# Graph layer over an 8192 x 8192 adjacency: 8 rows per partition, 4 MB loads, three PSUM buffers

## The diff under test

A partition holds R = 8 neighbouring rows, so there are NB = 8 blocks, and rows of `x` and of the output are moved in runs of 2 KB where they were 1 KB. `adj` is loaded in whole row tiles of 4 MB (32 KB per partition) with one semaphore per slot; the second round (r = 4 to 7 of block 0) is loaded in halves, and the last row tile in five pieces. PSUM is cut into three buffers of 3, 3 and 2 banks, so that a row tile has six pieces of 1536, 1536, 1024, 1536, 1536 and 1024 columns. The transposes use two banks, and the first three pieces of row tile 0 are made between them. The Newton step works on the sum of squares without a variance of its own, and the first square root of ScalarE is run on a constant at the start.

```diff
-    R = 4
+    R = 8
...
-    LAST = [(g * GC, GC) for g in range(NG - 1)] + [(N - GC, GC // 2), (N - GC // 2, GC // 4), (N - GC // 4, GC // 4)]
+    SLOTS = 4
+    BUFS = [(0, 3), (3, 3), (6, 2)]
+    NP = len(BUFS) * N // (BANKS * BANK)
...
+    LAST_LOADS = [(0, HC)] + [piece_columns(u) for u in range(NP // 2, NP - 1)]
+    LAST_LOADS += [(N - 2 * BANK, BANK), (N - BANK, BANK)]
+    LAST = [(*piece_columns(u), 0, u) for u in range(NP // 2)]
+    LAST += [(c, w, i, min(NP // 2 + i - 1, NP - 1)) for i, (c, w) in enumerate(LAST_LOADS) if i > 0]
...
-        adj_rows = sb("adj_rows", [P, R, N], fp32)
+        adj_rows = sb("adj_rows", [P, SLOTS, N], fp32)
...
-        adj_loaded = [[sem(f"adj_loaded{r}_{h}") for h in range(HALVES)] for r in range(R)]
+        adj_loaded = [sem(f"adj_loaded{s}") for s in range(SLOTS)]
...
-            for r in range(R):
-                for half in range(HALVES):
-                    load(0, r, half)
+            for r in range(SLOTS):
+                load(0, r)
+            for r in range(SLOTS, R):
+                slot_used(0, r, NP // 2)
+                load(0, r, 0, HC)
+                slot_used(0, r, NP)
+                load(0, r, HC, N)
             with sp.Fori(1, NB - 1) as b:
                 for r in range(R):
-                    for half in range(HALVES):
-                        slot_free(b, r, half)
-                        load(b, r, half)
+                    slot_used(b, r, NP)
+                    load(b, r)
             for r in range(R - 1):
-                for half in range(HALVES):
-                    slot_free(NB - 1, r, half)
-                    load(NB - 1, r, half)
-            for i, (c, w) in enumerate(LAST):
-                if c % HC == 0:
-                    slot_free(NB - 1, R - 1, c // HC)
-                sp.dma_start(adj_rows[:, R - 1, c:c + w],
+                slot_used(NB - 1, r, NP)
+                load(NB - 1, r)
+            slot_used(NB - 1, R - 1, NP)
+            for i, (c, w) in enumerate(LAST_LOADS):
+                sp.dma_start(adj_rows[:, SLOTS - 1, c:c + w],
                              adj_v[NB - 1, R - 1, :, c:c + w]).then_inc(last_loaded[i], 16)
...
-                for g in range(NG):
-                    if g * GC % HC == 0:
-                        dve.wait_ge(adj_loaded[r][g * GC // HC], b * 16 + 16)
-                    dve.wait_ge(gram_ready, b * GPB + (r * NG + g + 1))
-                    sum_columns(b, r, g * GC, GC, g).then_inc(gram_used, 1)
+            def sum_row_tile(i, k):
+                for u in range(NP):
+                    dve.wait_ge(gram_ready, i * RP + (k * NP + u + 1))
+                    c, w = piece_columns(u)
+                    sum_columns(k, c, w, partial[:, i * SLOTS + k, u:u + 1]).then_inc(gram_used, 1)
...
+            with dve.Fori(1, NI - 1) as i:
+                for k in range(SLOTS):
+                    dve.wait_ge(adj_loaded[k], i * 16 + 32)
+                    sum_row_tile(i, k)
+            for k in range(SLOTS - 1):
+                dve.wait_ge(adj_loaded[k], NI * 16 + 16)
+                sum_row_tile(NI - 1, k)
+            for i, (c, w, load, u) in enumerate(LAST):
+                dve.wait_ge(last_loaded[load], 16)
+                dve.wait_ge(gram_ready, (NT - 1) * NP + u + 1)
+                sum_columns(SLOTS - 1, c, w, last_partial[:, i:i + 1]).then_inc(gram_used, 1)
...
-            def half_free(b, r, g):
-                pe.wait_ge(gram_used, b * GPB + (r * NG + g))
+            def buffer_free(i, m):
+                pe.wait_ge(gram_used, i * RP + (m - 2))
```

More of the change, by code:

```diff
@@ L28, in gnn_layer, with piece_banks, piece_columns @@
     N, D = x.shape
-    R = 4
+    R = 8
     NB = N // (P * R)
-    HALVES = 2
-    HC = N // HALVES
-    GC = 2048
-    BANK = 512
-    GB = GC // BANK
-    NG = N // GC
-    GPB = NG * R
-    LAST = [(g * GC, GC) for g in range(NG - 1)] + [(N - GC, GC // 2), (N - GC // 2, GC // 4), (N - GC // 4, GC // 4)]
+    NT = NB * R
+    SLOTS = 4
+    NI = NT // SLOTS
+    RB = R // SLOTS
+    HC = N // 2
+    BANK = 512
+    BANKS = 8
+    BUFS = [(0, 3), (3, 3), (6, 2)]
+    NP = len(BUFS) * N // (BANKS * BANK)
+    RP = SLOTS * NP
+    def piece_banks(u):
+        return BUFS[u % len(BUFS)]
+    def piece_columns(u):
+        first, n = piece_banks(u)
+        return u // len(BUFS) * BANKS * BANK + first * BANK, n * BANK
     NQ = 4
@@ L43, in gnn_layer @@
     QT = QB * R
+    NU = NT // 4
+    UQ = NU // NQ
     PARTS = 2
-    PB = QB // PARTS
-    PT = PB * R
+    PT = QT // PARTS
+    PU = UQ // PARTS
+    TB = 2
+    LAST_LOADS = [(0, HC)] + [piece_columns(u) for u in range(NP // 2, NP - 1)]
+    LAST_LOADS += [(N - 2 * BANK, BANK), (N - BANK, BANK)]
+    LAST = [(*piece_columns(u), 0, u) for u in range(NP // 2)]
+    LAST += [(c, w, i, min(NP // 2 + i - 1, NP - 1)) for i, (c, w) in enumerate(LAST_LOADS) if i > 0]
     x_v = x.rearrange("(b p r) d -> p b (r d)", p=P, r=R)
@@ L70, in gnn_layer, with sq @@
         newton = sb("newton", [P, NQ, QT], fp32)
+        eps = sb("eps", [P, 2], fp32)
         ident = sb("ident", [P, P], fp32)
-        partial = sb("partial", [P, NB, R, len(LAST)], fp32)
+        partial = sb("partial", [P, NT, NP], fp32)
+        last_partial = sb("last_partial", [P, len(LAST)], fp32)
         unread = sb("unread", [P, len(LAST)], fp32)
         outer = sb("outer", [P, R], fp32)
-        gram = ctx.enter_context(nc.psum_tensor("gram", [P, 2, GC], fp32))
+        gram = ctx.enter_context(nc.psum_tensor("gram", [P, BANKS * BANK], fp32))
+        def sq(q):
+            return gram[:, q % 2 * QT * D:(q % 2 + 1) * QT * D].rearrange("p (t d) -> p t d", d=D)
         def bank(n):
-            return gram[:, 1, n % GB * BANK:(n % GB + 1) * BANK]
-        def sq(q):
-            return gram[:, 0, q % 2 * QT * D:(q % 2 + 1) * QT * D].rearrange("p (t d) -> p t d", d=D)
+            b = BANKS - TB + n % TB
+            return gram[:, b * BANK:(b + 1) * BANK]
         x_loaded = [sem(f"x_loaded{q}") for q in range(NQ)]
-        adj_loaded = [[sem(f"adj_loaded{r}_{h}") for h in range(HALVES)] for r in range(R)]
-        last_loaded = [sem(f"last_loaded{i}") for i in range(len(LAST))]
+        adj_loaded = [sem(f"adj_loaded{s}") for s in range(SLOTS)]
+        last_loaded = [sem(f"last_loaded{i}") for i in range(len(LAST_LOADS))]
         ident_zeroed = sem("ident_zeroed")
         ident_ready = sem("ident_ready")
+        eps_ready = sem("eps_ready")
         dve_step = sem("dve_step")
@@ L93, in gnn_layer @@
         squared = sem("squared")
-        variance = sem("variance")
+        squares_summed = sem("squares_summed")
         std_ready = sem("std_ready")
@@ L113, in _, with load, slot_used @@
         def _(sp):
[L114 to L120, removed]
+            def load(b, r, first=0, end=N):
+                sp.dma_start(adj_rows[:, r % SLOTS, first:end],
+                             adj_v[b, r, :, first:end]).then_inc(adj_loaded[r % SLOTS], 16)
+            def slot_used(b, r, pieces):
+                sp.wait_ge(gram_used, (b * RB + (r // SLOTS - 1)) * RP + (r % SLOTS * NP + pieces))
             for q in range(NQ):
                 sp.dma_start(base[:, q * QB:(q + 1) * QB, :], x_v[:, q * QB:(q + 1) * QB, :]).then_inc(x_loaded[q], 16)
-            for r in range(R):
-                for half in range(HALVES):
-                    load(0, r, half)
+            for r in range(SLOTS):
[5 more added lines that the diff above has]
+                load(0, r, HC, N)
             with sp.Fori(1, NB - 1) as b:
                 for r in range(R):
-                    for half in range(HALVES):
-                        slot_free(b, r, half)
-                        load(b, r, half)
+                    slot_used(b, r, NP)
+                    load(b, r)
             for r in range(R - 1):
-                for half in range(HALVES):
-                    slot_free(NB - 1, r, half)
-                    load(NB - 1, r, half)
-            for i, (c, w) in enumerate(LAST):
-                if c % HC == 0:
-                    slot_free(NB - 1, R - 1, c // HC)
-                sp.dma_start(adj_rows[:, R - 1, c:c + w],
+                slot_used(NB - 1, r, NP)
[3 more added lines that the diff above has]
+                sp.dma_start(adj_rows[:, SLOTS - 1, c:c + w],
                              adj_v[NB - 1, R - 1, :, c:c + w]).then_inc(last_loaded[i], 16)
@@ L176, in centre, with sum_squares @@
                                                in1=x_q, op0=ALU.mult, op1=ALU.subtract).then_inc(centred, 1)
-            def half_variance(q):
+            def sum_squares(q):
                 dve.wait_ge(squared, q + 1)
[L180 to L187, removed]
+                nc.vector.reduce_sum(squares[:, q, :], sq(q), AX.X).then_inc(squares_summed, 1)
             def normalise(q):
                 dve.wait_ge(std_ready, q + 1)
+                dve.wait_ge(squares_summed, q + 1)
                 y, t = rstd[:, q, :], newton[:, q, :]
```

(182 more changed lines are left out.)

11 lines of the change are left out of this document (7 added, 4 removed).

## The program it belongs to

```python
def reference(x, adj, t):
    m = mean(x, axis=-1); v = var(x, axis=-1)
    h = maximum((x - m) / sqrt(v + 1e-5), 0.0)
    Ah = adj @ h
    outer = 0.01 * sum(h * Ah, axis=1, keepdims=True)
    return x + (1.0 - 0.1 * h - outer)
```

## Where the time went without the edit

| what | value |
|---|---|
| time, median of 3 | 650.12 us |
| profiled execution: its span | 649.4 us |
| TensorE busy | 552.2 us (85%) |
| VectorE busy | 608.5 us (94%) |
| ScalarE busy | 138.1 us (21%) |
| DMA, mean over the span | 420 GB/s; 426 to 432 GB/s in the slices between the first and the last two |
| loads on the queue that brings x and adj | 4 of x, 132 of adj (126 of 2 MB) |
| median time from issue to landing of a 2 MB load | 29.1 us |

### One profiled run, no edit

How to read it: one execution, slowest core, us unless ns; L and a number is a source line. 1 busy time by engine, 2 the same in 40 slices (tenths; PEclk the granted TensorE clock), 3 DMA queues, 4 the chain that set the end, 5 groups by cost and what they waited for, 6 DMA issues and landing times.

```text
span 649.4 us, 7119 instructions
## 1 busy us (share of the span) xinstructions
PE 552.2 (85%) x2112; PEld 375.9 (58%) x2112; DVE 608.5 (94%) x569; ACT 138.1 (21%) x410; POOL 14.5 (2%) x14
## 2 busy tenths in 40 slices
PE   0589999999999999999999998888888888888886
PEld 0466666666666666666666666555555565655554
DVE  7989999999999999999999999899899989989988
ACT  3431221122112211221122112212212112112110
POOL 0071000000000000000000000000000000000000
PEclk9899999999999999999999999999999999999999
DMA  8999999999999999999999999999999999999994
GB/s 329 430 430 424 430 428 427 429 431 428 427 430 428 431 428 427 429 429 429 426 432 428 429 430 426 429 431 427 428 431 428 428 429 428 430 430 427 426 425 186
DMA packets 23572, 272.69 MB, mean 420 GB/s; under 512 B 2576, under 2 KB 6672, under 8 KB 7056
## 3 DMA queue, kind: packets, MB, share of 16 engines
q1 hardware_dynamic: 21120, 270.54, 98.0%
q10 hardware_dynamic: 2448, 2.10, 0.9%
HBM read 270.53 MB, written 2.10 MB: 420 GB/s over the span
## 4 chain that ended last, share of the span: by engine, by line
DMA 37%; PE 30%; DVE 18%; issue 13%; DVEq 1%; ACT 0%; SPq 0%
DMA adj_rows<-adj 36%; PE gram L261 29%; DVE adj_rows L224 14%; DVE h L175 1%; DVE total L174 1%; DVE half_var L180 1%; DVEq L224 1%; DVE h L199 1%; PE gram L288 1%; DMA base<-x 1%; DVE hilo L209 1%; ACT hT L321 0%; DVE hilo L208 0%; DVEq L233 0%; DVEq L236 0%
## 5 line engine op out<-in xcount | busy, mean ns | idle before, releaser
L224 DVE SCALAR_TENSOR_TENSOR adj_rows<-adj_rows,gram 128x2048 f32<-128x2048 f32 (+1 forms) x258 | 576.3, 2269 | 33.2 <-DMA adj_rows<-adj 20.0
L261 PE MATMUL gram<-hT,weights 128*128 128x512 f32 x2048 | 540.6, 406 | 68.0 <-DVE adj_rows L224 58.6
L261 PEld LDWEIGHTS gram<-hT,weights 128*128 128x128 f32 x2048 | 365.0, 188 | 243.2 <-DVE adj_rows L224 123.0
L326 ACT CAST weights<-hT 128x128 fp32r (+1 forms) x64 | 26.9, 421 | 379.4 <-PE gram L261 379.4
L347 ACT ACTIVATE unread<-partial 128x4 f32 (+1 forms) x64 | 13.1, 205 | 98.3 <-DVE adj_rows L224 94.8
L288 PE MATMUL gram<-ident,hilo 128*128 128x128 f32 x64 | 12.1, 367 | 24.3 <-DVE hilo L209 24.3
L327 ACT CAST weights<-hT 64x128 fp32r (+1 forms) x64 | 26.9, 420 | 0.7
L328 ACT CAST weights<-hT 64x128 fp32r (+1 forms) x64 | 26.9, 420 | 0.7
L288 PEld LDWEIGHTS gram<-ident,hilo 128*128 128x128 f32 x64 | 11.0, 194 | 25.0 <-issue 17.6
L351 ACT ACTIVATE base<-base,outer (+1 forms) x64 | 22.3, 349 | 7.9 <-ACT unread L347 0.3
L224 DVE DVE_READ_ACCUMULATOR adj_rows<-adj_rows,gram (+1 forms) x258 | 21.3, 83 | 0.0
(11 more groups left out here) (15 smaller groups left out, 8.3 us busy)
## 6 DMA issues: line engine op xcount, KB each, us to landing
adj_rows<-adj SPq DMA_DIRECT2D x126, 2048.0 KB, 29.1
adj_rows<-adj SPq DMA_DIRECT2D x3, 1024.0 KB, 32.4
base<-x SPq DMA_DIRECT2D x4, 512.0 KB, 6.0
out<-base ACTq DMA_DIRECT2D x15, 128.0 KB, 9.2
adj_rows<-adj SPq DMA_DIRECT2D x1, 512.0 KB, 33.2
adj_rows<-adj SPq DMA_DIRECT2D x2, 256.0 KB, 33.0
out<-base ACTq DMA_DIRECT2D x1, 96.0 KB, 4.9
out<-base ACTq DMA_DIRECT2D x1, 32.0 KB, 1.5
```

The source lines that it names most:

```text
L224: return nc.vector.scalar_tensor_tensor(out=a, in0=a, scalar=1.0, in1=gram[:, c // GC % 2, c % GC:c % GC + w], op0=ALU.mult, op1=ALU.mult, ...
L261: ins = nc.tensor.matmul(gram[:, g % 2, k * BANK:(k + 1) * BANK], weights[:, r % 2, s, :], hT[:, c:c + BANK], start=(s == 0), stop=(s == 1))
L326: nc.scalar.copy(weights[:, r % 2, 0, :], rows[:, b, r, :])
```

## A guess before measuring

The prediction took the stream of adj loads to bound the kernel: 650.1 us, plus 4.4 at the tail, less 2.8 in the stream, gives 651.7 us, with a range of 646.8 to 654.8.

## On the chip

About level: a run takes 0.12% less time than it did.

The kernel after takes 649.33 us, the kernel before 649.99 us (medians of 20 runs each). The ratio is 0.9988, with a 95% interval of 0.9983 to 0.9994: by the ratio 0.8 us faster, where 1.7 us slower was forecast. The profiled execution after has a span of 648.4 us; before it was 649.4 us.

The account below looks back on a forecast made before the run.

Parts of the forecast that it names:

- The stream of adj sets the time: Whole kernel: the queue loading adj keeps the 16 DMA engines busy for 98.0% of the span; the same bytes load after.
- Waiting for whole tiles costs 4.4 us at the tail: Tail: the landing at 633.28 us frees a full row tile, 9.0 us of work against 4.57 before, 4.4 us later.
- The stream gains 2.8 us: Stream of loads: 136 loads fall to 76, worth 2.3 us; longer runs for x and adj may give another 0.5 us.
- 38 ns: Price of each load's small closing packet, from the storing queue's 2448 packets at 0.9% of engine time; 60 fewer, 2.3 us.
- The strongest way to be faster: Whole adj stream: longer runs lift 428.5 GB/s to 432, 5 us beside 2.3, ending near 647.2 us; faster by over 0.2%: 0.28.
- The preparation is hidden: Start: first loads take the four slots regardless, so shorter chain, early TensorE pieces and third PSUM buffer give nothing at the end.
- 8 rows per partition: Loads of x: counted only as runs of 2 KB, which with 32 KB runs for adj may give another 0.5 us.
- The best slice of the page before: Profile before: its best slice ran at 432 GB/s, the rate longer runs might give the whole stream, from some 428.5.

## Afterwards

### Why the prediction was wrong

The change made the kernel 0.8 us faster (ratio 0.9988, interval 0.9983 to 0.9994), where 1.7 us slower was forecast. Two large movements nearly cancel. The last landing that VectorE waits for came 5.3 us earlier, mainly because adj comes in packets of 32 KB and in fewer loads; waiting for whole 4 MB tiles made the work behind that landing 4.3 us longer. The forecast had both movements, and the first of them at half its size. It also set at nothing the parts of the change that keep the longer loads fed at the start, and without them the kernel would not have been faster: with 4 MB loads alone in the kernel before, it came out 1.2 us slower. The outcome lies within 0.2% of the time before, to which a chance of 0.20 was given.

- *The stream of adj sets the time.* Right: between 200 and 600 us the DMA engines are full before and after, at 429 and 432 GB/s. The page's chain of waits names TensorE for 74% of the span after the change, but kernels that differ from it in the loads and the waits for them alone took 3.8 us less and 2.9 us more.
- *Waiting for whole tiles costs 4.4 us at the tail.* Right: VectorE's last addition starts 18.34 us after the last landing it waits for, where it was 14.01 us, so 4.3 us. With the last eight tiles loaded and awaited in halves, and the last one in its pieces, the kernel took 645.32 us, 3.8 us less than the kernel after.
- *The stream gains 2.8 us, of it 2.3 us for 60 fewer loads at 38 ns and 0.5 us for longer runs.* This step failed: the term was mis-sized, and the gain was 5.3 us. With 4 MB loads cut into 16 KB packets the kernel took 2.9 us more, and with x in 1 KB runs 0.85 us more, together 3.8 us where 0.5 was set. Cutting each load in two on top of the 16 KB packets cost 1.5 us for 59 loads, 25 ns each, where 38 ns were set. 2.9, 0.85 and 1.5 us make 5.3 us. Each of them is known to some 1 us only, so that the sum meets the movement of the landing this closely is luck. The stores of the output, also in 2 KB runs now, hold 0.6 us less of the 16 engines' time by their packet records (6.2 and 5.6 us); no run undid that.
- *Where the 38 ns came from.* They were the mean of the storing queue, which carries 1 KB packets and closing packets alike, so mostly the time of the bytes of 1 KB: by the packet records before the change a 1 KB packet takes 48 ns and a closing packet 9 ns. The price of a packet is what it costs beside its bytes, and that is read from two lengths: 8, 16 and 32 KB packets gave a landed tile every 9.86, 9.77 and 9.71 us, 6 to 7 ns for a packet. It holds from 8 to 32 KB: with 8 KB packets and PSUM in two buffers the kernel took 659.27 us, 9.2 us more than with two buffers and long packets, for 1488 more packets on each engine, 6.2 ns each.
- *The strongest way to be faster: longer runs lift the stream to 432 GB/s, 5 us, beside the 2.3 us for fewer loads, and it ends near 647.2 us.* The rate and the cause were named rightly, but over-priced together: the gain was 5.3 us, not 7.3. The best slice of the page before was no sign of it: the steady rate went from 429 to 432 over 400 us because the packets were longer.
- *The preparation is hidden, so its shorter chain, the early pieces and the third PSUM buffer give nothing.* This failed for the early pieces. In the kernel before, the first half slot is loaded anew at 44.2 us and the stream stays full; with whole 4 MB slots such a start is too late. With the first pieces made behind the transposes, the first slot was loaded anew at 44.7 us instead of 40.2 us and the kernel took 1.2 us more; the same with PSUM in two buffers took 2.9 us more than two buffers alone. In the kernel before with nothing but 4 MB loads, the stream fell to 404 GB/s between 40 and 60 us and 406 between 80 and 110, and the time was 651.48 us (ratio 1.0019, 1.0010 to 1.0029). The third buffer by itself changed the time by 0.4 us, within what can be measured; the shorter chain of the preparation was not tried alone.
- *8 rows per partition.* The prediction counted them through the runs of x only, and that is right as far as was tried: with 4 rows per partition and 4 MB loads the rate of adj between 200 and 600 us is 432 GB/s too.

The Trainium skill, page "DMA: Bandwidth & Descriptors", section "Why small descriptors are slow (HBM only)", gives each packet a fixed overhead of about 3 cycles, and each DMA operation 32 bytes of descriptor data. Taken as one operation for a packet, with the 850 MHz and the 32 bytes a cycle of a port in its section "Where 436 GB/s comes from", that makes an estimate of 4.7 ns. The runs agree in kind, with 6.2 ns; the page's example is a descriptor of 256 bytes, while here the cost was worth 2.9 us of 650 at 16 KB.

Open: in the trace of the kernel after, the landings of a late tile on the 16 engines are spread over 3.7 us, in that of the kernel with 16 KB packets over 2.3 us. The profiled landing moved by only 2.1 us between these two, and the medians by 2.9; the execution profiled after took 1.0 us more than its median, the other 0.1 us. Whether the wider spread made that execution longer, and what makes an engine lag, was not tried.

### What to carry to other kernels

In a stream that fills the DMA engines, price packets and loads apart, and read a packet's fixed cost from two lengths, not from a queue's mean. Long loads belong in the middle: near the end, load and wait in smaller pieces, and begin as many tiles ahead as the consumer's slack needs to catch up (here 0.7 us a tile against 4.3 us; halving the last tile but one alone gave 0.9 us, halving the last eight 3.8). Before lengthening a load, look whether its slots come free in time at the start, since work that was hidden with small slots can become the limit with large ones.

### What the hardware showed unexpectedly

A 2 MB load of 64 partitions was no substitute for one of 128: with tiles loaded as two halves by partitions, the stream fell from 432 to 218 GB/s and the kernel took 1243.57 us, while the DMA engines were shown as fully busy (share 1.01). The Trainium skill, page "SBUF — State Buffer", section "Door 1: The DMA port swizzle (why `[64,N]` ≈ `[32,N]`)", says that 64 partitions reach only half of the 16 ports, for about 218 GB/s; the trace agrees, with 218 GB/s.
